# New order of steps in the tail of a kernel of four image layers: scores, joins and key bias

## What was changed

In the third layer TensorE projects the last group ahead of the middle shift, the last four score blocks have a new order and come in one run ahead of the middle values, two matmuls of `keep_warm` and a wait in front of them are gone, and one middle value step comes ahead of the last shifted products. VectorE joins the three pairs of tiles into the accumulator itself, one after the other, and ScalarE divides (`l2_norm`), but for one tile that VectorE divides (`l2_norm_early`). In the fourth layer the key bias comes ahead of the scores, the parts of the first two score tiles are interleaved, and both halves of the value product come after them, the second behind the first turn of weights.

```diff
--- before.py
+++ after.py
@@ -80,7 +80,7 @@
...
 CROSS = ((0, EARLY, EARLY, MIDDLE), (EARLY, EARLY + 1, 0, MIDDLE), (EARLY + 1, MIDDLE, 0, MIDDLE),
-         (0, EARLY, MIDDLE, TILES), (EARLY, MIDDLE, MIDDLE, TILES), (MIDDLE, MIDDLE + 1, 0, TILES), (MIDDLE + 1, TILES, 0, TILES))
+         (0, EARLY, MIDDLE, TILES), (MIDDLE, MIDDLE + 1, 0, TILES), (EARLY, MIDDLE, MIDDLE, TILES), (MIDDLE + 1, TILES, 0, TILES))
 
@@ -215,8 +215,7 @@
...
         acc = table_rest[:, :, :].rearrange("p k c -> p (k c)")[:, 0:EARLY * (C + 1)].rearrange("p (t c) -> p t c", c=C + 1)
-        joined = spare[:, 3072:3072 + 2 * (C + 1)].rearrange("p (t c) -> p t c", c=C + 1)
-        acc_at = 3072 + 2 * (C + 1)
+        acc_at = 3072
         acc_middle = spare[:, acc_at:acc_at + MIDDLE * (C + 1)].rearrange("p (t c) -> p t c", c=C + 1)
@@ -418,7 +417,7 @@
...
         def cross_bank(n):
-            return (pc, pd, pc, pd, a1, pc, pd)[n]
+            return (pc, pd, pc, pd, pc, a1, pd)[n]
 
@@ -427,7 +426,7 @@
...
         def v3_bank(h):
-            return (b0, d1)[h]
+            return (d0, d1)[h]
 
@@ -827,11 +826,12 @@
...
                 pe.wait_ge(k2_copied, projected)
-                pe.wait_ge(v2_ready, projected)
-                if n >= 5:
-                    pe.wait_ge(cross_max, (3, 4)[n - 5])
-                elif n in (2, 3):
+                if n in (0, 5):
+                    pe.wait_ge(v2_ready, projected)
+                if n in (2, 3, 4):
                     pe.wait_ge(cross_max, n - 1)
+                elif n == 6:
+                    pe.wait_ge(cross_max, 4)
                 width = (key_end - key) * P
@@ -891,7 +891,7 @@
...
                 if t == EARLY:
-                    pe.wait_ge(cross_max, 5)
+                    pe.wait_ge(cross_max, 6)
                     pe.wait_ge(exp2_done, 7)
@@ -911,10 +911,11 @@
...
             def l2_turn(n):
-                pe.wait_ge(o2_early, n + 1)
+                pe.wait_ge(o2_late, (4, 6, 7)[n])
                 if n == 0:
-                    pe.wait_ge(o2_late, 2)
                     pe.wait_ge(exp2_done, len(EXPS2))
+                if n == 2:
+                    pe.wait_ge(o2_early, 1)
                 first, end = ENDS[n]
@@ -959,6 +960,7 @@
...
                     pe.wait_ge(scaled3, 3)
+                    pe.wait_ge(t3_low_ready, 1)
                     pe.wait_ge(x3_ready, len(ENDS))
@@ -966,13 +968,14 @@
...
 
-            def l3_scores(t):
-                if t == 0:
+            def l3_scores(t, parts=(0, 1, 2)):
+                if t == 0 and 0 in parts:
                     pe.wait_ge(t3_rounded, 1)
...
                     pe.wait_ge(exp3_done, t - 1)
-                for part, (q, k) in enumerate(((t3_high, x3_high), (t3_high, x3_low), (t3_low, x3_high))):
+                for part in parts:
+                    q, k = ((t3_high, x3_high), (t3_high, x3_low), (t3_low, x3_high))[part]
                     if t == 0 and part == 1:
@@ -980,13 +983,12 @@
...
                                                 stop=part == 2)
-                last.then_inc(s3_mm, 1)
+                if 2 in parts:
+                    last.then_inc(s3_mm, 1)
 
...
                 pe.wait_ge(exp3_done, t + 1)
-                if t == 0:
-                    pe.wait_ge(v3_ready, 1)
-                else:
+                if t:
                     pe.wait_ge(pt_act, t)
@@ -1151,29 +1153,27 @@
...
             keep_warm(a1, 2)
+            l2_project(2)
             l2_shift(1)
-            l2_project(2)
             l2_shifted(4)
             l2_shifted(5)
-            pe.wait_ge(cross_max, 2)
-            keep_warm(d0, 2)
             l2_cross(3)
...
             l2_shifted(8)
+            l2_cross(6)
             l2_values_middle(4)
-            l2_cross(6)
             l2_values_middle(5)
...
             l2_values_middle(0)
+            l2_values_middle(1)
             l2_shifted(9)
...
             l2_shifted(12)
-            l2_values_middle(1)
             l2_values_middle(2)
@@ -1197,12 +1197,14 @@
...
             l3_folded_queries()
+            l3_key_bias()
+            l3_scores(0, (0, 1))
+            l3_scores(1, (0,))
+            l3_scores(0, (2,))
+            l3_scores(1, (1, 2))
             l3_v(0)
-            l3_scores(0)
-            l3_key_bias()
-            l3_scores(1)
+            l3_turn(0)
             l3_v(1)
-            l3_turn(0)
             l3_scores(2)
@@ -1372,10 +1374,11 @@
...
 
-            def l2_norm_late(n):
-                act.wait_ge(inv2_done, 1)
-                t = MIDDLE + n
-                nc.scalar.activation(oT[:, t, :], oz_pair(0)[:, n, 0:C], ACT.Copy, scale=inv2[:, t:t + 1]).then_inc(o2_late, 1)
+            def l2_norm(t):
+                n = [t in range(*pair) for pair in LAST_PAIRS].index(True)
+                act.wait_ge(inv2_done, n + 1)
+                sums_of = oz_pair(0)[:, t - MIDDLE, 0:C] if n == 0 else acc_middle[:, t, 0:C]
+                nc.scalar.activation(oT[:, t, :], sums_of, ACT.Copy, scale=inv2[:, t:t + 1]).then_inc(o2_late, 1)
 
@@ -1534,11 +1537,16 @@
...
             l2_exp(15)
-            l2_norm_late(0)
-            l2_norm_late(1)
+            l2_norm(6)
+            l2_norm(7)
+            l2_norm(4)
+            l2_norm(5)
+            l2_norm(0)
+            l2_norm(1)
             load_table(ACT.Sqrt, 1)
...
             l3_squares(0)
+            l2_norm(3)
             l3_round(1)
@@ -1547,12 +1555,12 @@
...
             l3_folded_queries()
-            l3_v(0)
             l3_residual()
             l3_exp(0)
-            l3_v(1)
             l3_exp(1)
             l3_turn(0)
+            l3_v(0)
+            l3_v(1)
             l3_turn(1)
@@ -1795,13 +1803,15 @@
...
                 own = slice(*LAST_PAIRS[n])
-                nc.vector.tensor_tensor(joined, oz_pair(n), acc_middle[:, own, :], ALU.add)
-                dve.drain()
-                nc.vector.reciprocal(as_columns(inv2[:, own]), joined[:, :, C:C + 1])
-                dve.drain()
-                nc.vector.tensor_tensor(oT[:, own, :], joined[:, :, 0:C], as_columns(inv2[:, own]).to_broadcast([P, 2, C]),
-                                        ALU.mult).then_inc(o2_early, 1)
-                dve.drain()
+                to = acc_middle[:, own, :]
+                nc.vector.tensor_tensor(to, oz_pair(n), to, ALU.add)
+                dve.drain()
+                nc.vector.reciprocal(as_columns(inv2[:, own]), to[:, :, C:C + 1]).then_inc(inv2_done, 1)
+                dve.drain()
+
+            def l2_norm_early():
+                t = LAST_PAIRS[3][0]
+                nc.vector.tensor_scalar(oT[:, t, :], acc_middle[:, t, 0:C], inv2[:, t:t + 1], None, ALU.mult).then_inc(o2_early, 1)
 
@@ -1995,12 +2005,12 @@
...
             l2_cross(1)
+            l1_end(2)
             l2_cross(2)
-            l1_end(2)
             l2_shift(1)
             l2_project(2)
+            l2_cross(3)
             l2_used(1)
-            l2_cross(3)
             l2_cross(4)
@@ -2011,19 +2021,20 @@
...
             l2_join(1)
+            l2_join(2)
             l2_end(0)
-            l2_join(2)
+            l2_join(3)
+            l2_norm_early()
             l2_end(1)
-            l2_join(3)
             l2_end(2)
             l3_sum(2)
+            l3_variance()
             l3_own()
-            l3_variance()
             l3_scale()
...
             l3_low()
+            l3_key_bias()
             l3_folded_queries()
-            l3_key_bias()
             l3_max(0)
...
```

## What the kernel has to compute

```python
def _L2_conv_ref(x, wq, bq, wk, bk, wv, bv, gamma):
    ...
    q = jnp.einsum('oc,bcn->bno', wq, xf) + bq
    k = jnp.einsum('oc,bcn->bon', wk, xf) + bk[None, :, None]
    v = jnp.einsum('oc,bcn->bon', wv, xf) + bv[None, :, None]
    attn = jax.nn.softmax(jnp.einsum('bnq,bqm->bnm', q, k), axis=-1)
    out = jnp.einsum('bcm,bnm->bcn', v, attn)
    ...
    return gamma * out + x

def _L3_conv_ref(x, gn_w, gn_b, Wq, bq, Wk, bk, Wv, bv, Wp, bp):
    ...
    h = group_norm(x, gn_w, gn_b)
    q = nin(h, Wq, bq).reshape(B, C, H * W)
    k = nin(h, Wk, bk).reshape(B, C, H * W)
    v = nin(h, Wv, bv).reshape(B, C, H * W)
    w = jnp.einsum('bcn,bcm->bnm', q, k) * C ** (-0.5)
    w = jax.nn.softmax(w, axis=-1)
    h_out = jnp.einsum('bnm,bcm->bcn', w, v).reshape(B, C, H, W)
    h_out = nin(h_out, Wp, bp)
    out = x + h_out
    return out / math.sqrt(2.0)
```

## The kernel as it stood

| | |
|---|---|
| time before, median of 3 runs | 184.45 us (184.32 to 184.93) |
| the profiled execution's own time | 184.23 us |
| span of the slowest core (3) in the profile | 182.4 us |
| spans of all cores | 176.4, 181.9, 178.2, 182.4, 177.6, 177.3, 178.3, 177.8 us |
| PE busy | 166.3 us (91%) |
| DVE busy | 107.5 us (59%) |
| ACT busy | 79.0 us (43%) |
| POOL busy | 50.8 us (28%) |
| chain that ended last | PE 73%, DVE 11%, ACT 9%, issue 3%, DMA 2% |

### Profiler output for the unedited kernel

One profiled execution on the slowest core, in us unless ns is written; L12 is line 12 of the kernel. 1 busy time (PEld: TensorE's weight loads), 2 busy tenths in 40 slices (PEclk: granted clock), 3 DMA queues, 4 the chain that ended last, 5 costly groups with the idle time before them and its releaser, 6 DMA issues.

```text
span 182.4 us, 2996 instructions; the slowest of 8 cores (176.4 to 182.4 us)
## 1 busy us (share of the span) xinstructions
PE 166.3 (91%) x1121; PEld 103.4 (57%) x1121; DVE 107.5 (59%) x259; ACT 79.0 (43%) x161; POOL 50.8 (28%) x60
## 2 busy tenths in 40 slices
PE   7989999989999999999989996985879959998994
PEld 2655542786446444343445444953769835777993
DVE  1778860286989789608745681464642476466531
ACT  3844476265721211212035253527538565417440
POOL 3050000000754855755754572006000060100000
PEclk9969999999999999999999998799999995899999
DMA  4610000002111111111111211000000000000001
GB/s 149 214 73 0 4 0 0 2 5 58 32 43 43 38 38 43 43 31 43 47 43 29 58 33 30 0 0 0 4 0 0 0 0 2 4 0 0 4 2 58
DMA packets 2641, 5.33 MB, mean 29 GB/s; under 512 B 834, under 2 KB 1474, under 8 KB 2498
## 3 DMA queue, kind: packets, MB, share of 16 engines
q0 software_dynamic: 1280, 2.62, 5.2%
q1 hardware_dynamic: 1058, 1.99, 3.5%
q10 hardware_dynamic: 288, 0.52, 0.8%
HBM read 4.61 MB, written 0.52 MB: 28 GB/s over the span
## 4 chain that ended last, share of the span: by engine, by line
PE 73%; DVE 11%; ACT 9%; issue 3%; DMA 2%; DVEq 2%; ACTq 0%
PE pc L713 14%; PE pa L888 4%; PE pq L696 3%; PE pq L591 3%; PE pd L1006 3%; PE pq L713 3%; PE pq L762 2%; PE pc L605 2%; PE pa L524 2%; PE pc L524 2%; PE pd L605 2%; DVE neg_parts L1760 2%; PE pq L888 2%; DMA x<-x_dram 2%; PE pq L993 2%
## 5 line engine op out<-in xcount | busy, mean ns | idle before, releaser
L499 POOL DMA_INDIRECT got<-cell_table,rows_all x40 | 40.1, 1002 | 56.9 <-DMA cell_table<-tabS 32.1
L713 PE MATMUL pc<-hots,table 128*128 128x512 bf16 x144 | 33.3, 380 | 0.0
L713 PEld LDWEIGHTS pc<-hots,table 128*128 128x128 bf16 x144 | 13.3, 98 | 16.4 <-issue 1.7
L1669 DVE TENSOR_SCALAR hots<-asked,wts 128x512 bf16<-128x512 f16 x64 | 18.9, 366 | 0.1
L888 PE MATMUL pa<-vT,expT 128*128 128x129 f32 x84 | 11.2, 284 | 0.6 <-DVE neg_parts L1760 0.5
L888 PEld LDWEIGHTS pa<-vT,expT 128*128 128x128 f32 x84 | 10.6, 200 | 1.5 <-DVE neg_parts L1760 0.9
L1264 ACT ACTIVATE expT<-pq 128x512 f32<-128x512 f32 x16 | 8.8, 599 | 5.2 <-PE pq L591 5.0
L1223 ACT ACTIVATE spread<-pa 128x512 f32<-128x512 f32 x8 | 4.8, 597 | 14.3 <-PE pa L734 12.0
L1223 ACT ACTIVATE samplesT<-pa 80x256 f32<-80x256 f32 x8 | 3.0, 375 | 13.9 <-PE pa L754 13.9
L1711 DVE TENSOR_TENSOR product<-pc,spread 128x512 f32<-128x512 f32 x6 | 4.2, 692 | 6.2 <-ACT spread L1223 5.7
L1006 PE MATMUL pd<-hots 128*128 128x128 f32 x64 | 7.8, 275 | 0.0
(11 more groups left out here) (341 smaller groups left out, 330.3 us busy)
## 6 DMA issues: line engine op xcount, KB each, us to landing
wts<-weights_dram SPq DMA_DIRECT2D x1, 1260.0 KB, 5.6
got<-cell_table,rows_all POOLq DMA_INDIRECT x40
x<-x_dram ACTq DMA_DIRECT2D x2, 256.0 KB, 3.8
cell_table<-tabS SPq DMA_DIRECT2D x4, 64.0 KB
out_dram<-hots SPq DMA_DIRECT2D x1, 128.0 KB, 1.8
out_dram<-hots SPq DMA_DIRECT2D x2, 64.0 KB, 1.6
wts<-weights_dram SPq DMA_DIRECT2D x1, 96.5 KB, 3.7
wts<-weights_dram SPq DMA_DIRECT2D x1, 71.0 KB, 3.2
```

The costliest lines, as they stand in the source:

```text
L499: nc.gpsimd.indirect_dma_start(got[:, t, k, :], None, table, bass.IndirectOffsetOnAxis(ap=rows_all[:, at:at + 1], axis=0)).then_inc(got_se ...
L713: last = nc.tensor.matmul(gathered_bank(i), table16[:, k, n, :], hots[:, i % SLOTS, k, :], start=k == 0 and n == 0, stop=k == TCHUNKS - 1 ...
L1669: nc.vector.tensor_scalar(hots[:, i % SLOTS, k, :], asked[:, copied(a, h) - 1, :], wt("cell_ids")[:, k:k + 1], None, ALU.is_equal).then_in ...
```

## A guess before measuring

The prediction took one TensorE queue, stopping only for hand-overs from VectorE and ScalarE, to set the end on the slowest core. Sum: 184.45 - 1.0 + 0.1 + 0.2 = 183.75, say 183.7 us, range 182.7 to 184.8.

## On the chip

Faster: a run takes 1.0% less time than it did.

The changed kernel took 183.0 us (median of 4 runs, 182.3 to 183.67) against 184.38 us for the kernel before (4 runs, 184.01 to 184.93). The ratio is 0.9898, with an interval of 0.9853 to 0.9944: faster by 1.0%. The forecast was 183.7 us, 0.4% less than 184.45. The time lies in the range, but the gain is more than twice the one forecast. Some executions are disturbed, with the cores 0 to 3 or 4 to 7 slower than the others as a group; the ratios leave these out and the medians count them, so the two can differ, and the profiled execution before is one of them (a median span of 180.0 us on cores 0 to 3 and 177.7 us on cores 4 to 7).

A forecast was written before the change was run, and what follows sets the result against it.

The forecast's parts named there:

- TensorE's queue sets the end, and hand-overs are time: Where the change acts, one TensorE queue sets the end, stopping only for VectorE and ScalarE hand-overs; shorter hand-overs save time.
- Third layer's scores: Second attention's scores and maxima: middle values at about 131.2 instead of 130.36, last shift within 0.1 to 0.2 us; loss 0.1 us.
- Joins in a row: Third layer's joins and divisions: last division ends near 149.2, so the turn at 150.25 comes 1.0 us sooner.
- The table load: ScalarE's load of 1.28 us, in idle time until now, moves to about 146.1 and delays the first sum by 0.6 us.
- The statistics wait for the fillers, so they follow.: Statistics behind the turn wait for TensorE's own filler matmuls, so they follow the turn and its 1.0 us gain is kept.
- First scores of layer four: Last attention: first softmax about 0.7 us sooner, but the 1.05 us value product stands behind the first turn; loss 0.2 us.
- The strongest way to the other side: Values' wait for the later maximum (0.9 us) not made up, ScalarE's divisions give back half the joins' gain: about 185.0 us.

The follow-up runs named there:

- run 14: Not a label but a count: the changed kernel without an edit, run 14 times beside the kernel before; median 184.84 us against 184.19 us, ratio 0.998.

## Afterwards

### Why the prediction had the sign and not the size

**Main cause of the measured outcome.** The comparison gave 183.0 us against 184.38 us. What the change itself is shown to bring is 0.44 us: the path from the first cross scores of the third layer to the end took 58.24 us instead of 58.68 us on a core at full clock, that is with a granted clock of 1.00 throughout. The joins and divisions make it: with these alone the same part took 58.25 us. The rest of the 1.4 us is not shown to belong to the change. Between the slowest cores of the two profiles (spans of 181.6 and 182.4 us) the part is 1.61 us shorter, and 1.2 us of that is the clock. Before, the granted clock was 0.50 (1.2 GHz) from 150 to 156.8 us, through the last turn, the filler matmuls and the biases, and the part took 2.3 us more than at full clock (60.97 against 58.68 us). After, the core had two shorter low stretches, which cost 1.1 us (59.36 against 58.25 us). Against this, the core after had started the part 0.79 us later. These are two single executions, and the same kernel, run 14 times in a later comparison, had a ratio of 0.998 (0.9937 to 1.0024) to the kernel before. So how much of the 1% would last is open.

**TensorE's queue sets the end, and hand-overs are time.** This held in part. At full clock the hand-overs summed as durations should. But the forecast took the rows of one core, the slowest, whose clock was low in just the stretch it argued about, and let them stand for the path. The same seven filler matmuls took 3.15 us there and 1.67 us on a core at full clock. And it had no term for when a core reaches this part. In all nine profiles of these kernels the slowest core was the one that reached it last, at 119.07 to 122.76 us, where others reached it from 114.05 us on, and the steps ahead of it were not changed.

**Third layer's scores: a loss of 0.1 us.** On the slowest cores the last shift came 15.59 us behind the first cross scores instead of 15.49, as forecast, but with 3.4 us of low clock ahead of it. At full clock it came 0.2 us sooner (15.30 against 15.50). The new order then gave most of this back: with the order of scores, projection and middle values changed alone, the first turn came 10.76 us behind the last shift instead of 10.61. What the forecast left out is what the reorder did ahead of the shift. The projection's four copies on ScalarE now stand ahead of the shift's, so TensorE idles 2.1 us. Behind that idle time the clock was 0.50 for 3.4 to 6.8 us on seven of eight cores, and on five of them the shift came 16.5 to 17.2 us behind the first cross scores. The kernel with this order alone took 185.75 us (7 runs), 1.7% more than before by its ratio. With nine filler matmuls in the idle time the low stretch was gone on all eight cores, and the shift came at 15.3 us on all. The Trainium skill, page "TensorE: Matmul & The Clock Gate", section "What's actually happening", says that the throttled state is the default and that activity releases it. The traces agree: 0.50 behind the idle time, and 1.00 where it was filled.

**Joins in a row: 1.0 us.** At full clock this term was right for the last turn. With the joins and divisions changed alone it came 14.75 us behind the last shift instead of 15.70, which is 0.95 us sooner: the first turn 0.22 us later, since it waits for further divisions on ScalarE (two take 0.70 us), and the last 1.17 us sooner behind it. In the whole change the gain is 0.79 us (14.91 us), as the new order of scores takes 0.15 us of it. The table load moved nearly as forecast: on the slowest core it stood 27.4 us behind the first cross scores, where the forecast's 146.1 us is 27.0 us behind them, and the last turn waited 1.3 us for the division behind it.

**"The statistics wait for the fillers, so they follow."** This is the step that failed. The forecast put the stretch from the last turn to layer four's first scores at no change. At full clock the fillers are done early and the biases wait for VectorE's scale; the way from the last turn to the biases grew from 3.68 to 4.23 us and gave back 0.55 us of the joins' gain. On the slowest cores, where the clock was low in this stretch, the whole of it to the first scores shrank by 0.97 us (5.65 and 2.84 us before, 5.12 and 2.40 us after), as the low clock covered less of it. That alone is more than the 0.86 us by which the part's gain between these two cores (1.61 us) exceeds the forecast (0.75 us). The obvious suspect for the 0.55 us was the combination of the core's own half of x, 0.75 us on VectorE, which the change put between variance and scale. With it ahead of the variance again the way took 4.20 us, so its place alone is not the cause. VectorE then reached the reciprocal of the scale 3.45 us behind the last turn, against 2.94 us in the kernel before: the own half took 0.16 us more, and the second step of the variance started 0.34 us later behind the first. Why these two grew stays open. GpSimd worked on the low part of x beside the own half, which in the kernel before it had done earlier, and no run changed that alone.

**First scores of layer four: a loss of 0.2 us.** The mechanism was right. The first turn of weights came 0.86 us sooner, the value product behind it took the gain back, and the second turn stood 8.52 us behind the first scores instead of 8.49, a loss of 0.03 us. With this part changed alone the ratio was 1.0007.

**The sum.** At full clock the parts changed alone gave 0.10 us for the order of scores (a part of 58.58 us), 0.43 us for the joins with the 0.55 us of the statistics taken off, and 0.01 us for the last layer (58.67 us). Together that is 0.54 us, and the whole change gave 0.44 us, against the 0.75 us forecast from one core. The measured 1.4 us was larger than both. The forecast had no term for where the low clock falls, nor for when the slowest core begins, and the two profiles differ in both. That the time came out inside the stated range is therefore luck in part: the sum missed a loss of 0.55 us on the path, and it had nothing for the 1.2 us that the clock made between the two slowest cores. The strongest way to the other side, 185.0 us through the wait for the later maximum, did not come about; the middle values began 0.97 us later (12.26 against 11.29 us behind the first cross scores), as feared, but the shift behind them only 0.10 us.

### What to carry to other kernels

Where one core of several sets the time, read the path on a core whose clock was full throughout as well as on the slowest, and sum the change on both; a waiting time that fillers hide at the low clock is on the path at full clock. Reordering queues in front of a wait can leave TensorE idle where it was busy: count the idle time that a new order makes, and not only the one that it removes. Here 2.1 us of it cost nothing by themselves, and the low clock behind them cost up to 1.9 us (17.21 against 15.30 us to the last shift). And when a kernel scatters by 3% from run to run, four runs of a 0.4% change can show 1%. The distance between two instructions on all cores tells more than the total, which goes by the core that begins last.

### What was unexpected of the hardware

The low clock costs nothing or much by where it falls. In the changed kernel, run once more, two cores had 3.4 us of it ahead of the last shift and still reached the shift at 15.30 and 15.32 us, as a core at full clock does. In the kernel before, four cores had 3.4 us of it at 121 to 125 us, and it cost 0.2 to 0.5 us (the last shift at 15.69 to 15.97 us instead of 15.50). The same 3.4 us at the group norm, on core 4 of the kernel before, cost 1.3 us (7.51 us from the last turn to the first scores of layer four instead of 6.19). That fits a stretch ahead of the shift in which TensorE also waits for VectorE's maxima, and one at the group norm that is full of matmuls.

In the three kernels without the joins part, 10 of 24 cores had a low stretch between the first turn and the first scores of layer four, and 4 of these lasted 6.8 us; in the six profiles with it, 11 of 48 cores had one, and none lasted over 4 us. That fits a path with less idle time for TensorE between the turns (5.09 against 3.93 us from first to last), but no run here changed that idle time alone.
